# Two post-norm layers on eight cores: a shorter gate chain, first-half heads in front, turned scores ten steps behind

## The chip, the cores and the metric

One Trainium2 chip, all eight cores. A core takes one batch row of 512 tokens, two cores share a row, and each of the two writes two of its four tiles of 128 tokens; no core waits for another. Time is device microseconds (us) of the slowest core. TensorE is called PE, VectorE DVE, ScalarE ACT, GpSimd POOL and SyncE SP. A tile is 128 tokens; "half" means two tiles (256 tokens) of the core's row.

## The reference

```python
x = L0_attn_hidden_states                       # (4, 512, 256)
x = layernorm(x + linear_attention(x))          # 16 heads of 128, 4 key/value heads, elu+1, normalised by a sum
x = layernorm(x + gated_update(x))              # 8 experts: gate by a projected score, the best one's rank-8 update
x = layernorm(x + softmax_attention(x))         # 16 heads of 16
x = layernorm(x + two_of_eight_experts(x))      # silu(gate)*up, plus a low-rank part

# gated_update, cut to what matters
x_diff = x - mean_diff[n]                        # for each expert n
score  = (select_weight[n].T @ (x_diff / norm(x_diff)))**2, summed
gate   = sigmoid(slope[n] * (score - center[n])) # the largest gate picks n
out    = (1 - gate) * x + gate * (bias[n] + degen[n] @ (update[n].T @ (x - debias[n])))
```

## The kernel before, in words

Every engine has its own stream, written out by hand in the order in which it runs, and semaphores join the streams. The order of the code is the order of the work; there is no planner. So where a step stands in a loop of one engine decides what it queues behind there.

**Linear attention (0 to 110 us).** PE projects keys and values, forms the 128x128 states, and folds each head's state with the output weights into a map (`output_map`, L502). In a loop over `i` = 0 to 31 (16 heads of the first half of the tokens, then 16 of the second) `factor` (L521) spreads a head's denominator over the partitions, DVE's `scale` (L1280) multiplies, ACT's `scaled_hi` (L986) and a `scaled_lo` on DVE or POOL split the result into a high and a low part, and `project` (L531) adds its product to the half's output in PSUM. The half's sum is finished by `project(15)` and `project(31)`.

**The gated update of one half (called the gate chain here).** It is spliced into the same loops: `residual` (L1304) adds the input, `stats`, `merge` and POOL's `rstd` give the layer norm, `normalize` (L1324) writes x1 into `xf`; `turn_x1` (L561) transposes x1, `x1T_out` (L995) copies it out, `select` (L567) multiplies it by the 136 columns of `fw` (scores, ranks, mean differences), `projections` (L1340) subtracts constants, `gate_scores` (L1347), `gate_exp` (L1008) and `gate_pick` (L1360) choose the expert, `turn_hm`, `hmT_out` and `update` (L585) form the update, `add_update` (L1375) adds it; a second norm gives x2, which is turned, split into high and low parts and fed to `query_key` (L601).

**Softmax attention (116 to 168 us).** Keys and queries are placed by small matmuls (`place_quad`, L619) into rows per head. A loop over steps `u` handles one head per step: `score` (L672) gives scores whose row maxima DVE takes (`maximum`, L1396); after four heads (a group `G`) `split_maxima`, `turn_max` (L678) and ACT's `shift_out` (L1041) make shifts, which SP moves by two small transfers (L352) into spare rows of the queries; `LAG` = 11 steps behind, `turned_score` (L696) gives scores with keys on the partitions, already shifted, ACT takes exponentials (`exponential`, L1047), and `context` (L702) multiplies them by the values. Each group covers four heads against one half of the keys; `GROUP_TURNS` (L68) gives the order: pairs of (half, group of heads). A group against the second half waits for the gate chain of the second half, whose steps stand at `u` = 0 to 14 of the same loop. When a head group has both halves, `context_out` (L1427) normalises it; `out_project(0)` (L753) needs the first two head groups finished, and its result goes through `add_attention`, a norm and `turn_x3(0)`.

```python
            for u in range(US + LAG + 8):
                v = u - LAG
...
                    mm = score(u, t)
...
                        mm = turned_score(v, t)
...
                if u == 6:
                    turn_x2(1)
                if u == 7:
                    query_key(2)
                if u in BUSY_AT:
                    keep_busy(*BUSY_AT[u])
```

`keep_busy(n, bank)` (L725) is filler: n matmuls of 512 columns whose result nobody reads.

**Experts (168 to 186 us).** Two tiles, each with route, gate, up, turn and down products and the last norm.

## Time and profile before

| what | value |
|---|---|
| median of 3 runs | 188.15 us (187.37 to 188.39) |
| the profiled execution, its own time | 187.4 us |
| its span (slowest core, core 1) | 185.6 us; fastest core 182.0 us |
| busy in the span | PE 88%, DVE 66%, ACT 54%, POOL 26% |
| mean granted TensorE clock of the cores | 0.967 to 0.985 |
| chain that ended last, by engine | PE 63%, DVE 16%, issue 7%, ACT 5%, DMA 5% |

Busy shares are averages over stages with different limits. The profiled execution's time is 1.8 us above its span; the sum of the prediction is made against 187.4 us, since its durations come from that execution. The granted clock is 1.00 for 2.4 GHz and 0.50 for 1.2 GHz.

### The profile page before, as it was taken

The numbers are of one execution on the slowest core, as the hardware profiler recorded it, in microseconds if no ns is written. First come the engines' busy times: TensorE is split into PE (matmuls) and PEld (weight loads), VectorE is DVE, ScalarE is ACT, GpSimd is POOL, SyncE is SP. The second block draws the span as 40 slices with busy tenths as digits, with TensorE's granted clock in tenths as the row PEclk, the third lists the DMA queues.
The fourth block names the chain that finished last, engine by engine and source line by source line (L and its number), as shares of the span: only waits on it lengthen the run. The fifth ranks groups of instructions, "written<-read, shape, count | busy, mean of one in ns | idle before, by whom it ended". The sixth has DMA issues, their size and how long they took to land.

```text
span 185.6 us, 3440 instructions; the slowest of 8 cores (182.0 to 185.6 us)
## 1 busy us (share of the span) xinstructions
PE 162.4 (88%) x1183; PEld 129.7 (70%) x1183; DVE 121.7 (66%) x310; ACT 100.7 (54%) x246; POOL 49.0 (26%) x57
## 2 busy tenths in 40 slices
PE   7839998999998999997894886998899899899981
PEld 5627888997886889886793775765675555557860
DVE  0046995775688758669385556868557999346772
ACT  2044645787785876664545116453278877872220
POOL 2000966699301321256535110022000000010111
PEclk9975999999999999999799999999999999999999
DMA  6889985280000000000000000000000000000001
GB/s 178 232 280 213 282 283 174 106 348 7 0 0 0 4 0 0 4 0 0 2 5 0 0 0 0 4 0 4 0 5 2 2 5 7 2 4 0 0 4 57
DMA packets 5717, 10.26 MB, mean 55 GB/s; under 512 B 1852, under 2 KB 3268, under 8 KB 5572
## 3 DMA queue, kind: packets, MB, share of 16 engines
q1 hardware_dynamic: 5412, 8.99, 15.5%
q10 hardware_dynamic: 288, 1.05, 2.1%
q8 instruction: 10, 0.16, 0.3%
q14 instruction: 7, 0.06, 0.1%
HBM read 9.71 MB, written 0.26 MB: 54 GB/s over the span
## 4 chain that ended last, share of the span: by engine, by line
PE 63%; DVE 16%; issue 7%; ACT 5%; DMA 5%; POOL 1%; SPq 0%; POOLq 0%; DVEq 0%; ACTq 0%
PE bank L482 12%; PE bank L543 7%; DMA xT<-in_xT 5%; PE bank L675 4%; PE bank L513 4%; DVE nmax L1398 4%; PE bank L713 3%; PE bank L448 3%; PE bank L729 3%; PE bank L454 2%; PE bank L451 2%; PE bank L778 2%; PE bank L498 2%; PE bank L465 2%; PE bank L700 2%
## 5 line engine op out<-in xcount | busy, mean ns | idle before, releaser
L1398 DVE TENSOR_REDUCE nmax<-bank 128x2 f32<-128x512 f32 x32 | 21.7, 688 | 5.0 <-PE bank L675 4.6
L383 POOL TENSOR_TENSOR ln_rstd<-ln_mv,half 128x2 f32<-128x2 f32 (+1 forms) x8 | 5.0, 625 | 74.3 <-DVE ln_mv L1321 74.3
L1053 ACT ACTIVATE probs<-bank 128x512 f32<-128x512 f32 x32 | 18.3, 595 | 3.2 <-PE bank L700 2.8
L950 ACT ACTIVATE eq<-bank,bq_neg 128x256 f32<-128x256 f32 x32 | 15.1, 473 | 8.6 <-PE bank L482 7.9
L482 PE MATMUL bank<-xT_hi,wq_lo 128*128 128x256 f32 x64 | 19.5, 304 | 0.0
L1260 DVE SCALAR_TENSOR_TENSOR sq<-bank,bq,eq 128x256 f32<-128x256 f32 x32 | 15.2, 480 | 5.1 <-ACT eq L954 5.1
L482 PE MATMUL bank<-xT_lo,wq_hi 128*128 128x256 f32 x64 | 17.8, 278 | 0.0
L482 PE MATMUL bank<-xT_hi,wq_hi 128*128 128x256 f32 x64 | 17.8, 278 | 0.0
L1284 DVE TENSOR_TENSOR sq<-sq,bank 128x256 f32<-128x256 f32 x32 | 12.6, 408 | 7.8 <-PE bank L527 7.8
L675 PE MATMUL bank<-ks,qs 48*128 48x256 f32 x64 | 14.3, 321 | 2.2 <-DVE nmax L1398 1.3
L675 PEld LDWEIGHTS bank<-ks,qs 48*128 48x128 f32 x64 | 8.9, 185 | 9.2 <-issue 6.7
L365 POOL TENSOR_TENSOR wq_lo<-sq,wq_hi 128x1024 fp32r<-128x1024 f32 x4 | 9.9, 2484 | 20.0 <-ACT wq_hi L966 19.9
L371 POOL TENSOR_TENSOR s_lo<-sq,s_hi 128x256 fp32r<-128x256 f32 x12 | 8.8, 738 | 24.0 <-ACT s_hi L993 23.9
L543 PE MATMUL bank<-m_hi,s_late 128*128 128x256 f32 x64 | 14.4, 298 | 0.0
L700 PE MATMUL bank<-qs,ks 64*128 64x256 f32 x64 | 13.4, 323 | 0.3 <-ACT probs L1053 0.3
L954 ACT ACTIVATE eq<-eq 128x256 f32<-128x256 f32 x32 | 12.8, 407 | 0.1
L482 PEld LDWEIGHTS bank<-xT_hi,wq_lo 128*128 128x128 f32 x64 | 12.0, 188 | 1.0 <-issue 0.4
L482 PEld LDWEIGHTS bank<-xT_lo,wq_hi 128*128 128x128 f32 x64 | 12.0, 188 | 0.2
L482 PEld LDWEIGHTS bank<-xT_hi,wq_hi 128*128 128x128 f32 x64 | 12.0, 188 | 0.0
L371 POOL TENSOR_TENSOR s_late<-sq,s_late 128x256 fp32r<-128x256 f32 x12 | 8.8, 740 | 11.6 <-ACT s_late L993 11.6
L543 PEld LDWEIGHTS bank<-m_hi,s_late 128*128 128x128 f32 x64 | 11.2, 197 | 0.8 <-issue 0.8
L993 ACT ACTIVATE s_hi<-sq 128x256 fp32r<-128x256 f32 x16 | 6.6, 414 | 7.2 <-DVE sq L1284 7.2
(231 smaller groups left out, 438.9 us busy)
## 6 DMA issues: line engine op xcount, KB each, us to landing
sq<-in_wqT SPq DMA_DIRECT2D x4, 512.0 KB, 11.0
wo<-in_woT SPq DMA_DIRECT2D x1, 2048.0 KB, 16.7
raw<-in_wqkv SPq DMA_DIRECT2D x1, 768.0 KB, 5.4
raw<-in_win SPq DMA_DIRECT2D x1, 648.0 KB, 6.7
sq<-in_wkT ACTq DMA_DIRECT2D x1, 512.0 KB, 3.6
xT<-in_xT SPq DMA_DIRECT2D x2, 256.0 KB, 8.7
sq<-in_wvT ACTq DMA_DIRECT2D x1, 512.0 KB, 9.5
x<-in_x SPq DMA_DIRECT2D x1, 512.0 KB, 7.9
```

What stands on the lines that cost most here:

```text
L365: pool.tensor_tensor(wq_lo[:, :, chunk_q(c)], raw_q[:, :, chunk_q(c)], wq_hi[:, :, chunk_q(c)].bitcast(F32), ALU.subtract).then_inc(wq_lo_ ...
L371: pool.tensor_tensor(lo_slot(i), sq[:, n, half_tokens(X)], hi_slot(i).bitcast(F32), ALU.subtract).then_inc(s_lo_ready[1], 1)
L482: mm = pe.matmul(bank[home][:, 0:TH], lhs, rhs, start=m == 0, stop=m == 3 * KD - 1)
L543: mm = pe.matmul(bank_y[X][:, t * D:(t + 1) * D], lhs, rhs, start=n == 0 and m == 0 and t == 0, stop=n == H0 - 1 and m == 2, skip_group_ch ...
L675: return pe.matmul(bank_s[u % 2][:, t * TH:(t + 1) * TH], qs[rows_of(par, ROWS_S), slot, t * P:(t + 1) * P], ks[rows_of(par, ROWS_S), slot ...
L700: return pe.matmul(bank_st[u % 2][:, t * TH:(t + 1) * TH], ks[rows_of(par, ROW_TILE), slot, key], qs[rows_of(par, ROW_TILE), slot, :], sta ...
L950: act.activation(eq[:, i % EXP_RING, :], bank[query_home(i)][:, 0:TH], ACT.Relu, bias=bq_neg[:, h:h + 1], scale=-1.0).then_inc(eq_capped, 1)
L954: act.activation(eq[:, i % EXP_RING, :], eq[:, i % EXP_RING, :], ACT.Exp, scale=-1.0).then_inc(eq_ready, 1)
L1053: act.activation(probs[:, u % PROBS, :], bank_st[u % 2][:, :], ACT.Exp, scale=SCALE1).then_inc(p_ready, 1)
L1260: dve.scalar_tensor_tensor(out=sq[:, n, half_tokens(X)], in0=bank[query_home(i)][:, 0:TH], scalar=bq1[:, h:h + 1], in1=eq[:, i % EXP_RING, ...
L1284: dve.tensor_tensor(sq[:, n, half_tokens(X)], sq[:, n, half_tokens(X)], bank[factor_home(i)][:, 0:TH], ALU.mult).then_inc(scaled, 1)
L1398: dve.tensor_reduce(nmax[:, u // 4, :, u % 4], bank_s[u % 2][:, :].rearrange("p (t n) -> p t n", t=TPH), AX.X, ALU.max, negate=True).then_ ...
```

## The change

- `turn_x1` transposes the raw residual `x` instead of the normalised `xf`, at `i` = 17 instead of 19, and no longer waits for the norm. To make up for it, the columns of `fw` are centred once (one more pair of sums in `constant_sums`, one more DVE operation at the start), and `projections` multiplies by the row's `rstd` in two operations instead of one.
- Gate steps of the first half stand earlier: `select` 20 to 18, `gate_scores` 20 to 18, `gate_pick` 23 to 20, `turn_hm` 26 to 23, `update` 27 to 24, `add_update` from behind the loop to 24; ACT's row sums for the output weights move from this stretch to `u` = 6 to 8 of the attention loop. The second norm of the first half runs tile by tile (three `X2_PARTS` in place of two halves), its `rstd` on POOL ahead of the last low part, and the low parts of heads 30 and 31 go from POOL to DVE. `turn_x2` and `query_key(0)` stand ahead of `project(30)` and `project(31)`.
- `query_key(1)` and `select(1)` move behind the first scores; the gate chain of the second half stands 1 to 4 steps later in the loop. `LAG` is 10, and the four groups against the first half come first. `out_project(0)` stands at `u` = 38.
- Filler: 4, 5 and 4 matmuls in the first gate chain (4 before), 21 in the attention loop (29 before), and it waits for the last denominators.

```diff
-LAG = 11
+LAG = 10
-GROUP_TURNS = ((0, 0), (0, 1), (0, 2), (1, 0), (1, 1), (0, 3), (1, 2), (1, 3))
+GROUP_TURNS = ((0, 0), (0, 1), (0, 2), (0, 3), (1, 0), (1, 1), (1, 2), (1, 3))
...
-            return LO_BY_POOL[i // H0][i % 4]
+            return LO_BY_POOL[i // H0][i % 4] if i < LATE_LO else 0
...
+                if i == 28:
+                    for t in range(TPH):
+                        rstd(2, t, slice(t, t + 1))
...
-                for k in range(KD):
-                    mm = pe.matmul(bank_n[:, 0:W0], ones_pp[:, :], fprod[:, k, :], start=k == 0, stop=k == KD - 1)
+                for i, rows in enumerate((fprod, fw)):
+                    for k in range(KD):
+                        mm = pe.matmul(bank_n[:, i * W0:(i + 1) * W0], ones_pp[:, :], rows[:, k, :], start=k == 0, stop=k == KD - 1)
...
-                take(0)
-                pe.wait_ge(x1_ready, TPH * (X + 1))
-                turn(xf, TPH * X, TPH, 0).then_inc(x1T_done, 1)
+                take(X1_HOMES[X])
+                pe.wait_ge(res_ready, X + 1)
+                turn(x, TPH * X, TPH, X1_HOMES[X]).then_inc(x1T_done, 1)
...
-                if i == 19:
+                if i == 17:
                     turn_x1(0)
-                if i == 20:
+                if i == 18:
+                    keep_busy(4, 5)
                     select(0)
-                if i == 26:
+                if i == 23:
+                    keep_busy(5, 5)
                     turn_hm(0)
-                if i == 27:
+                if i == 24:
                     update(0)
+                if i == 28:
+                    turn_x2(0)
+                    turn_x2(1)
+                if i == 29:
+                    keep_busy(4, 5)
+                    query_key(0)
...
-                if u == 6:
-                    turn_x2(1)
-                if u == 7:
+                if 6 <= u <= 9:
+                    value_part(0, u - 6)
+                if u == 9:
+                    turn_x2(2)
+                if u == 11:
                     query_key(2)
...
-                if u == 9:
+                if u == 13:
                     place_quad(2 * QUAD)
-                if 10 <= u <= 13:
-                    value_part(1, u - 10)
-                if u == 37:
+                if 14 <= u <= 17:
+                    value_part(1, u - 14)
+                if u == 38:
                     out_project(0)
...
-                dve.tensor_tensor(pr[:, :, :], by_k(1)[:, :, 0:W0], over_tiles(fconst[:, :], TPH), ALU.subtract).then_inc(pr_ready, 1)
+                for t in range(TPH):
+                    T_ = TPH * X + t
+                    dve.scalar_tensor_tensor(out=pr[:, t, :], in0=by_k(1)[:, t, 0:W0], scalar=ln[1]["rstd"][:, T_:T_ + 1], in1=fconst[:, :],
+                                             op0=ALU.mult, op1=ALU.subtract).then_inc(pr_ready, 1)
...
+                dve.scalar_tensor_tensor(out=fw[:, :, :], in0=over_tiles(bank_n[:, W0:2 * W0], KD), scalar=-1 / D, in1=fw[:, :, :],
+                                         op0=ALU.mult, op1=ALU.add).then_inc(fconst_ready, 1)
...
-                if i == 20:
+                if i == 18:
                     projections(0)
                     gate_scores(0)
-                if i == 23:
+                if i == 20:
                     gate_pick(0)
-            add_update(0)
-            merge(2, half_tiles(0))
-            normalize(2, 0, xf, xf, range(0, TPH), x2_ready)
+                if i == 24:
+                    add_update(0)
+                if i in (25, 26):
+                    normalize(2, i - 25, xf, xf, (i - 25,), x2_ready)
+                if i in (27, 28):
+                    scaled_lo(i + 3)
...
-BUSY_AT = {1: (7, 5), 3: (5, 2), 5: (4, 1), 6: (3, 1), 8: (6, 5), 10: (1, 6), 12: (1, 1), 14: (2, 1)}
+BUSY_AT = {2: (3, 1), 4: (4, 1), 6: (4, 5), 7: (2, 5), 8: (3, 5), 10: (3, 5), 12: (2, 1)}
```

How the streams read at three places. First DVE, from the pick of the first half's expert on (L1371 and L1402 write `hm`, `sq` are scaled heads, `xf` the normalised half, `ln_mv` mean and variance). Before:

```order
L1371 TENSOR_TENSOR hm<-pr,hm 128x2x64
L1284 TENSOR_TENSOR sq<-sq,bank 128x256 x3
L1381 SCALAR_TENSOR_TENSOR xf<-xf,keep,bank 128x256 x2
L1315 BN_STATS bn_all<-xf 128x6 x2
L1321 BN_AGGR ln_mv<-bn_all 128x2 x2
L1327 TENSOR_SCALAR xf<-xf,ln_mv,ln_rstd 128x256 x2
L1307 TENSOR_TENSOR x<-bank,x 128x512
```

With the change:

```order
L1412 SCALAR_TENSOR_TENSOR xf<-xf,keep,bank 128x256 x2
L1342 BN_STATS bn_all<-xf 128x6
L1348 BN_AGGR ln_mv<-bn_all 128x2
L1342 BN_STATS bn_all<-xf 128x6
L1348 BN_AGGR ln_mv<-bn_all 128x2
L1311 TENSOR_TENSOR sq<-sq,bank 128x256
L1354 TENSOR_SCALAR xf<-xf,ln_mv,ln_rstd 128x256
L1311 TENSOR_TENSOR sq<-sq,bank 128x256
L1354 TENSOR_SCALAR xf<-xf,ln_mv,ln_rstd 128x256
L1317 TENSOR_TENSOR s_late<-sq,s_late 128x256 x2
L1426 TENSOR_TENSOR x2T_lo<-bank,x2T_hi 128x2x128 x2
L1430 TENSOR_TENSOR qk_lo<-bank,qk_hi 128x512
```

The update's addition now stands ahead of the last two scaled heads, and two low parts (L1317) stand ahead of the split of the turned x2. Second ACT, between the squares (L1006, L1025) and the copy of the turned `hm`. Before:

```order
L1006 ACTIVATE squared,ssq<-xf 128x256 x2
L993 ACTIVATE s_hi<-sq 128x256
L1096 ACTIVATE squared,row_sum<-wo 128x256
L993 ACTIVATE s_hi<-sq 128x256
L1010 ACTIVATE gt_e<-gt_zc 128x16
L993 ACTIVATE s_late<-sq 128x256
L1100 ACTIVATE row_mean<-row_sum 128x1
L1102 ACTIVATE wo<-wo,row_mean 128x256
...
L1014 ACTIVATE hmT<-bank 72x256
```

With the change:

```order
L1018 ACTIVATE x1T<-bank 128x512
L1013 ACTIVATE s_late<-sq 128x256
L1025 ACTIVATE squared,ssq<-xf 128x256 x2
L1029 ACTIVATE gt_e<-gt_zc 128x16
L1013 ACTIVATE s_hi<-sq 128x256 x3
L1033 ACTIVATE hmT<-bank 72x256
```

The gate's exponential and the copy of `hm` no longer stand behind row sums and centrings. Third PE, at the loop's end (L700 and L712 are turned scores, L713 and L725 contexts, L760 and L773 the output product, L558 and L571 the turned x3). Before:

```order
L700 MATMUL bank<-qs,ks 128x256 x4
L760 MATMUL bank<-wo,cx 128x256 x2
L700 MATMUL bank<-qs,ks 128x256 x2
L721 MATMUL bank<-ident,ctT 128x128 x2
L700 MATMUL bank<-qs,ks 128x256 x2
L713 MATMUL bank<-probs,v 32x256 x8
L700 MATMUL bank<-qs,ks 128x256 x4
L558 MATMUL bank<-ident,xk 128x128 x2
L700 MATMUL bank<-qs,ks 128x256 x2
```

With the change:

```order
L712 MATMUL bank<-qs,ks 128x256 x2
L725 MATMUL bank<-probs,v 32x256 x8
L773 MATMUL bank<-wo,cx 128x256 x2
L712 MATMUL bank<-qs,ks 128x256 x6
L733 MATMUL bank<-ident,ctT 128x128 x2
L571 MATMUL bank<-ident,xk 128x128 x2
L751 MATMUL bank<-ident,xk 128x128 x2
L725 MATMUL bank<-probs,v 32x256 x8
```

Between the output product and the turned x3 there stood eight turned-score matmuls, a turn and a context; now there stand six turned-score matmuls and a turn, and the turned x3 stands behind all turned scores.

## Rows read from the trace of the kernel before

**Rows 1.** Windows, core 1: us, then busy of each engine, granted clock, DMA.
```profile
90.00:92.00 2.00, 1.96 (x10) 1.69 (x9) 0.42 (x1) 1.41 (x5) 1.59 (x3) 0.54 0.02 4
...
98.00:100.00 2.00, 0.66 (x6) 0.60 (x6) 1.83 (x10) 0.35 (x2) 0.01 (x1) 1.00 0.00 0
```

**Rows 2.** Timeline, 84 to 107: start us, us, engine, line, operation, [idle before].
```profile
84.47 0.68 DVE L1307 TENSOR_TENSOR x<-bank,x 128x512 f32<-128x512 f32 x1
...
86.51 0.41 DVE L1284 TENSOR_TENSOR sq<-sq,bank 128x256 f32<-128x256 f32 x1
...
87.24 1.55 DVE L1327 TENSOR_SCALAR xf<-x,ln_mv,ln_rstd 128x256 f32<-128x256 f32 x2
...
90.53 2.15 PE L573 MATMUL bank<-fw,x1T 128*128 128x136 f32 x8
...
92.72 0.44 DVE L1344 TENSOR_TENSOR pr<-bank,fconst 128x272 f32<-128x272 f32 x1 [1.77 <-PE bank L573]
...
94.84 0.17 DVE L1358 TENSOR_SCALAR gt_zc<-gt_z 128x16 f32<-128x16 f32 x1
...
96.64 0.71 DVE L1363 TENSOR_SCALAR gt_e<-gt_e 128x16 f32<-128x16 f32 x1 [0.57 <-ACT gt_e L1010]
...
99.00 0.29 DVE L1371 TENSOR_TENSOR hm<-pr,hm 128x128 f32<-128x128 f32 x1
...
101.39 0.36 ACT L1014 ACTIVATE hmT<-bank 72x256 f32<-72x256 f32 x1
...
101.89 1.10 PE L590 MATMUL bank<-down,hmT 72*128 72x256 f32 x4 [1.37 <-ACT hmT L1014]
...
105.75 0.73 DVE L1327 TENSOR_SCALAR xf<-xf,ln_mv,ln_rstd 128x256 f32<-128x256 f32 x2 [0.82 <-POOL ln_rstd L383]
```

**Rows 3.** Chain that ended last, in order of time: start us, us, what.
```profile
37.58 0.60 PE bank L552 x4
...
108.96 1.67 PE bank L614 x12
...
111.60 0.59 ACT qk_hi L1023
...
113.50 0.70 DVE qk_lo L1394
...
114.44 0.76 PE bank L633 x15
...
116.03 0.51 PE bank L675 x4
...
134.58 0.74 PE bank L633 x16
```

**Rows 4.** Timeline: the second half's residual and filler matmuls.
```profile
106.40 0.68 DVE L1307 TENSOR_TENSOR x<-bank,x 128x512 f32<-128x512 f32 x1
...
117.98 1.78 PE L729 MATMUL bank<-m_hi 128*128 128x512 f32 x7
```

**Rows 5.** Timeline: weighted values of groups, output product, x3.
```profile
141.68 1.07 PE L713 MATMUL bank<-probs,v 128*32 128x256 f32 x16
...
159.95 1.07 PE L713 MATMUL bank<-probs,v 128*32 128x256 f32 x16
...
161.38 1.13 PE L760 MATMUL bank<-wo,cx 128*128 128x256 f32 x4
...
164.41 0.41 DVE L1327 TENSOR_SCALAR xk<-xk,ln_mv,ln_rstd 128x256 f32<-128x256 f32 x1
...
167.18 1.07 PE L713 MATMUL bank<-probs,v 128*32 128x256 f32 x16
```

**Rows 6.** Timeline: a group's maxima copied, and the step five later.
```profile
147.84 0.36 ACT L1045 ACTIVATE sh<-bank 8x256 fp32r<-8x256 f32 x1
...
151.41 0.35 PE L675 MATMUL bank<-ks,qs 48*128 48x256 f32 x1 [0.28 <-DVE nmax L1398]
```

**Rows 7.** Windows, core 1: last tenth in which its two transfers moved bytes.
```profile
150.20:150.30 0.10, 0.10 (x3) 0.10 (x4) 0.10 (x2) 0.10 (x1) 0.00 (x0) 1.00 0.07 21
```

More of the change, by code:

```diff
@@ L589, in update, with turn_x2 @@
                 for t in range(TPH):
-                    mm = pe.matmul(by_k(1)[:, t, :], hmT[:, t * P:(t + 1) * P], down0[:, :], start=True, stop=True)
-                mm.then_inc(up_done, 1)
-                last_read[1] = (r2_ready, TPH * (X + 1))
-            def turn_x2(X):
-                home = X2_HOMES[X]
+                    take(UPDATE_HOMES[X][t])
+                    pe.matmul(bank[UPDATE_HOMES[X][t]][:, 0:D], hmT[:, t * P:(t + 1) * P], down0[:, :], start=True, stop=True).then_inc(up_done, 1)
+                    last_read[UPDATE_HOMES[X][t]] = (r2_ready, TPH * X + t + 1)
+            def turn_x2(n):
+                home, t0, tiles = X2_PARTS[n]
                 take(home)
-                pe.wait_ge(x2_ready, TPH * (X + 1))
-                turn(xf, TPH * X, TPH, home).then_inc(x2T_done, 1)
-                last_read[home] = (x2T_lo_ready, X + 1)
+                pe.wait_ge(x2_ready, t0 + tiles)
+                turn(xf, t0, tiles, home).then_inc(x2T_done, 1)
+                last_read[home] = (x2T_lo_ready, n + 1)
             def query_key(i):
@@ L898, in _ @@
                     turn_max(G)
+                if u == 0:
+                    select(1)
                 if u == 1:
-                    value(0)
-                if u == 2:
+                    query_key(1)
+                if u == 3:
+                    place_quad(QUAD)
+                if u == 4:
                     turn_hm(1)
-                if u == 3:
+                if u == 5:
                     update(1)
-                    place_quad(QUAD)
-                if u == 6:
-                    turn_x2(1)
-                if u == 7:
+                if 6 <= u <= 9:
[3 more added lines that the diff above has]
+                if u == 11:
                     query_key(2)
@@ L996, in x1T_out @@
                 act.wait_ge(x1T_done, X + 1)
-                if X:
-                    act.wait_ge(pr_done, X)
-                act.activation(x1T[:, :, :], by_k(0), ACT.Copy).then_inc(x1T_ready, 1)
+                act.wait_ge(*((pr_done, X) if X else (place_ready, 1)))
+                act.activation(x1T[:, :, :], by_k(X1_HOMES[X]), ACT.Copy).then_inc(x1T_ready, 1)
             def squares(X):
@@ L1206, in _ @@
                     rescale_exp(GROUP_TURNS[G][1])
-                if u == 1:
+                if u in (3, 4, 5, 6):
+                    placed_out(u + 1)
+                if u == 4:
                     hmT_out(1)
-                if u == 3:
-                    placed_out(4)
-                    placed_out(5)
-                if u == 4:
+                if u == 9:
+                    x2T_out(2)
+                if u == 10:
                     value_out(0)
-                    placed_out(6)
-                    placed_out(7)
+                if u == 11:
+                    qk_out(2)
+                if u == 13:
+                    placed_out(8)
+                    placed_out(9)
+                    placed_out(10)
+                if u == 14:
+                    placed_out(11)
+                if u == 18:
+                    value_out(1)
                 if u == 6:
-                    x2T_out(1)
+                    sum_rows(0)
+                    sum_rows(1)
                 if u == 7:
-                    qk_out(2)
-                if 9 <= u <= 12:
-                    placed_out(u - 1)
-                if u == 14:
-                    value_out(1)
+                    sum_rows(2)
+                    centre_rows(0)
+                if u == 8:
+                    centre_rows(1)
+                    centre_rows(2)
                 if u == US + LAG:
@@ L1581, in _ @@
                     scale(i + LOOK)
-                if i + LOOK - 1 < HALVES * H0 and not lo_by_pool(i + LOOK - 1):
+                if i + LOOK - 1 < LATE_LO and not lo_by_pool(i + LOOK - 1):
                     scaled_lo(i + LOOK - 1)
@@ L1609, in _ @@
             merge(1, half_tiles(1))
[L1610 removed]
+            maximum(0)
             normalize(1, 1, xf, x, range(TPH, NT), x1_ready)
[L1612 to L1617 removed]
             for u in range(US + LAG + 10):
@@ L1626, in _ @@
                     context_out(G)
-                if u in (19, 23, 31, 39):
-                    rescale((19, 23, 31, 39).index(u))
+                if u in (23, 27, 31, 35):
+                    rescale((u - 23) // 4)
+                if u == 0:
+                    projections(1)
+                    gate_scores(1)
                 if u == 2:
+                    qk_rest(1)
+                    gate_pick(1)
+                if u == 5:
                     add_update(1)
-                    merge(2, half_tiles(1))
-                if u == 4:
-                    normalize(2, 1, xf, xf, range(TPH, NT), x2_ready)
-                if u == 6:
-                    x2T_rest(1)
-                if u == 7:
+                if u == 8:
+                    normalize(2, 2, xf, xf, range(TPH, NT), x2_ready)
+                if u == 10:
+                    x2T_rest(2)
+                if u == 12:
                     qk_rest(2)
-                if u == 37:
+                if u == 38:
                     add_attention()
-                if u == 39:
+                if u == 40:
                     normalize(3, 0, xk, xk, (0,), x3_ready)
+                if u == 42:
+                    x3T_rest(0)
                 if u == 43:
-                    x3T_rest(0)
-                if u == 44:
                     route_top(0)
```

107 lines of the change are left out of this document (53 added, 54 removed).

## The prediction

> **What bounds the kernel now.** I read the chain of waits first, then the timeline and windows of the stretches where the chain leaves PE. Until the last query product PE works almost without a gap, and only an added matmul counts there. From 84 to 116 us it is a latency chain: the gate chain of the first half passes DVE, ACT, POOL and PE in turn, and PE is a third busy in 98 to 100 us [rows 1]. The residual starts at 84.47, the first query/key product at 108.96 and the first score at 116.03 [rows 2, 3]. From 116 to 142 us scores run between the gate chain of the second half, which starts at its residual (106.40) and ends where its keys are placed (134.58) [rows 3, 4]. From the first context at 141.68 the loop turns over in about 3.65 us for four heads: five groups from 141.68 to 159.95 [rows 5]. PE sets that pace. Then comes a tail of 18.4 us behind the last context at 167.18 [rows 5].
>
> **a. Start to first score.** Now the residual's four transposes need no norm. ACT copies them (0.59, as a copy of this size in [rows 3]) before 88.0, and the projections (2.15 at a granted clock of 0.54, so about 1.1 at full clock) end by 89.1 [rows 1, 2]. DVE is free about then too: its normalisation ends at 88.79 and one scaled head (0.4, the L1284 row) follows [rows 2]. So the gate starts at 89.2, where it started at 92.7. From there:
>
> - Projections to clipped gate input: 92.72 to 95.01 was 2.3 [rows 2]. Two operations now replace one of 0.44; their price lies between 0.44 and twice that, and I take 0.65, since each has half the elements. 91.7.
> - Exponential to `hm`: formerly three scaled heads and an ACT queue of row sums stood between 95.01 and 96.64; now two scaled heads (0.8). 92.5. The pick took 96.64 to 99.29, 2.65, with a first operation of 0.71 where one of the same shape takes 0.17 [rows 2]. POOL was splitting heads then. I take 2.2 with bounds 2.1 and 2.7. 94.7.
> - `hm` to its turned copy: 99.29 to 101.75, 2.5, of which ACT's row sums held most [rows 2]. Now a transpose, one scaled head and one high part stand before it: 1.2. 95.9.
> - Update: 1.1 [rows 2], behind one projection already issued. 97.2.
> - Second norm to x2: 102.99 to 106.48, 3.5 [rows 2]. By tiles the second tile's power on POOL still ends the chain, and two scaled heads of 0.4 stand between. I take 3.4. 100.6.
> - x2 to the query/key product: 106.48 to 108.96, 2.5. The two low parts moved from POOL to DVE stand ahead of the split (0.4 each) and the split is in two pieces, but transposes and copies of the first tile run under the norm of the second. PE has one projection and four filler matmuls (0.25 each [rows 4]) to do. 2.0. 102.6.
> - Product 1.67, copy 0.59, low part 0.70, placing 0.76 [rows 3], keys and queries out 0.85 (as 115.19 to 116.03), gaps 0.3: 107.5.
>
> Before, the last item took 7.1, because the copy stood behind x1T's and the placing behind the second product, the turned x1 and `select`. The first score comes at 107.5 in place of 116.03: **-8.5**.
>
> **b. First score to first context.** Before 116.03 to 141.68, 25.7 [rows 3, 5]. The second half's residual now stands behind the first product's split on DVE, at 105.8 in place of 106.40, so this chain hardly starts earlier. Before, 28.2 passed from its residual to its placing. It loses the norm ahead of the transposes and, with 21 filler matmuls for 29, 2.0 of PE; its steps stand later in the loop, where each waits for the maxima of the steps ahead of it. Following the streams I get the placing at 131.2 and the first context, one step behind it, at 132.5: 25.0 after the first score, **-0.7**. Bounds: -2 if no step waits on DVE, +2.1 if the chain takes its 28.2 again.
>
> **c. First context to the sixth.** 18.3 before. The four value parts of the second half now fall behind the first context: three matmuls each, twelve took 1.67 [rows 3], so 1.7. ACT has the four key copies in front of its exponentials there; one copy of 128x512 takes 0.59 [rows 3], the cost lies between 0 and 2.4, and I take 0.6 since ACT has about 0.5 to spare in each group. **+2.3**.
>
> **d. The end of the loop.** `out_project(0)` began at 161.38, its x3 was ready at 164.82, and the last context began at 167.18 [rows 5]. Now the product waits for the context of the seventh group. From the sixth context (159.95), followed through the streams with exponentials of 0.6 (as ACT's copies of this size) between turned scores: seventh context 163.4, product 164.4 to 165.4, x3 ready 2.3 later (as before: 162.51 to 164.82), at 167.8. PE then turns x3 and the attention residual (0.4 and 0.65), and the last context begins at 168.9: **+1.7**. Bounds 0 (x3 hidden after all) and 2.1. Route and gate behind it are unchanged.
>
> **e. Constant sums.** As many matmuls again as at 37.58, 0.60 in a stretch where PE has no gap [rows 3]: **+0.6**. DVE's centring of `fw` (one operation of 128x272, 0.44 by [rows 2]) stands where DVE waits for ACT. Were that cover gone, it would cost its 0.44. The row sums moved on ACT cost 0: they now stand at steps 6 to 8, where ACT has only key copies, and their user is 30 steps off. Ten steps instead of eleven: in b.
>
> Sum: -8.5 - 0.7 + 2.3 + 1.7 + 0.6 = **-4.6**, 187.4 to 182.8 for an execution like the profiled one. The median of the runs is 0.75 above that execution, so 188.15 becomes **183.5**.
>
> **Two rules against the traces.** POOL and DVE: the normalisation at 87.24 took 1.55 for two tiles beside POOL's low parts, the one at 105.75 with POOL idle 0.73 [rows 2]. The Trainium skill (SBUF — State Buffer, section "SBUF: two separate sides") says that VectorE and GpSimd share one port pair, which whoever starts first holds for its whole instruction, and that a DVE operation with two SBUF inputs is shut out too. By that rule the pick, now right behind two scaled heads whose low parts POOL takes, would meet it twice; by the excess of [rows 2], 0.54 each, that is 1.1, of which my 2.2 holds 0.1, and the median would be 184.5 in place of 183.5, within the range. TensorE's clock is the rival below.
>
> **Rivals.**
>
> 1. *The second half's chain takes the place.* It starts only 0.6 earlier. If it again takes 28.2, its placing comes at 134.0, 2.8 later than in b, and all behind it moves: 186.3. For it: three of its steps stand later in the loop, behind more maxima. Against: less filler, no norm ahead. Chance 0.20.
>
> 2. *The clock falls elsewhere.* On core 1 the granted clock was 0.54 in 90 to 92 us, right behind the normalisation for which PE had waited; 1.2 instead of 2.4 GHz made the projections cost 2.15 [rows 1, 2], 1.1 too much, and slowed the heads behind them by about 0.4. I assume that it stays up. If it falls in the gate chain and once more in the score loop, where filler shrinks by 8 of 29, that is 1.5 twice: 186.5. For it: PE still waits between fillers. Against: at 98 to 100 PE was busy 0.66 of 2 us and the clock stayed at 1.00 [rows 1]. The Trainium skill (TensorE: Matmul & The Clock Gate, section "What's actually happening") has the clock throttled by default and released by activity; by that rule, less filler speaks for this rival. Chance 0.15.
>
> 3. *The shifts come late, and the kernel is slower.* A group's maxima are copied until 148.20, and its transfers last moved bytes at 150.3 [rows 6, 7], 2.1 later. The turned scores that need them stood six steps behind the turn, now five: 151.41 in this group [rows 6]. Slack 1.1. If the two transfers took over 3.2, each of seven groups would wait for the excess on PE; at 3.9 the gain is gone, and at 4.1 it is 183.5 + 7 x 0.9 = 189.8 against 188.15 before. For it: five steps are shorter where no scores run. Against: all transfers in the trace take about this. Chance 0.04.
>
> 4. *The first half's chain is even shorter,* or DVE never holds the second: b at its bound and c without ACT's share, 181.6. Chance 0.10.
>
> The forecast itself 0.51. It stretches from 182 to 185.5 by the bounds of the pick (0.5), of c (+1.8) and of d (-1.7, +0.4). The range is 181.5 to 186.8: it takes in rivals 1, 2 and most of 4.
>
> A measurement of this kernel tells about 0.5% from no change, 0.9 us. Faster: forecast, 1, 2 and 4, less their upper edges, 0.91. Same 0.04, slower 0.05.
>
> **What would show it.** a: the first score near 107.5 to 108, the projections of the first half about 1.1 at granted clock 1.00, the turned `hm` copied within 1.3 of `hm`. b: second residual near 106, its keys placed near 131. c: groups of four at 3.65 once values are done. d: PE idle about a microsecond ahead of the turned x3. e: eight passes for the constant sums. The prediction is wrong if the first score comes after 111, if the placing comes after 133, or if turned scores wait for SP's transfers.

## The result: 211.8 us, 11.6% slower, at half clock through most of the score loop

| | before | after |
|---|---|---|
| median of 5 runs | 187.78 us (186.92 to 188.39) | 211.82 us (207.89 to 215.29) |
| ratio, with its 95% interval (see below) | | 1.1156 (1.1087 to 1.1225) |
| profiled execution, span of its slowest core | 187.4 us, 185.6 (core 1) | 207.9 us, 206.1 (core 0) |
| mean granted TensorE clock of the cores | 0.967 to 0.985 | 0.851 to 0.904 |
| median span of a core over all runs | 183.6 us (its runs beside `cover`) | 203.7 us |

The forecast was 183.5, faster. The experiments ran on other chips, where the kernel before took 187.5 to 187.7. Ratios here leave out the runs in which one die ran longer at a lower granted clock and those over 1.5% above the fastest of their kernel, which makes 1.1156 of the medians' 1.128; and the first measurements of `swap`, `lag11`, `before_lag10` and `cover_swap` fell on a chip that held two to eight of its cores at 0.81 whatever the kernel (before: 200.5), so each was repeated on another, as `_b`.

**The first part went as forecast.** Timeline of after, core 1: residual, gate, `hm`, update, query/key product, first score:

```profile
81.52 0.68 DVE L1334 TENSOR_TENSOR x<-bank,x 128x512 f32<-128x512 f32 x1
...
86.26 0.63 DVE L1374 SCALAR_TENSOR_TENSOR pr<-bank,ln_rstd,fconst 128x136 f32<-128x136 f32 x2
...
92.20 0.29 DVE L1402 TENSOR_TENSOR hm<-pr,hm 128x128 f32<-128x128 f32 x1
...
93.70 1.05 PE L603 MATMUL bank<-down,hmT 72*128 72x256 f32 x4
...
100.04 0.28 PE L626 MATMUL bank<-x2T_hi,wqkv_lo 128*128 128x256 f32 x1
...
104.95 0.47 PE L687 MATMUL bank<-ks,qs 48*128 48x256 f32 x2 [0.26 <-issue]
```

From the residual to the first score 23.43 us pass, where it was 116.03 - 84.47 = 31.56 [rows 2, 3]: 8.1 less (forecast 8.5).

**Then the clock goes.** Windows of after, core 1 (window, its length, busy of PE, PEld, DVE, ACT and POOL, then the granted clock, DMA share and GB/s):

```profile
124.00:128.00 4.00, 4.00 (x25) 3.05 (x23) 2.45 (x6) 2.42 (x5) 0.00 (x0) 1.00 0.02 6
128.00:132.00 4.00, 2.66 (x28) 1.73 (x26) 2.19 (x4) 2.38 (x6) 0.00 (x0) 0.92 0.01 2
132.00:136.00 4.00, 3.40 (x21) 1.90 (x22) 0.00 (x0) 2.00 (x4) 0.00 (x0) 0.50 0.00 0
...
160.00:164.00 4.00, 3.23 (x17) 2.23 (x17) 2.99 (x9) 1.98 (x4) 0.00 (x0) 0.50 0.01 4
...
180.00:184.00 4.00, 3.32 (x14) 2.18 (x13) 1.87 (x6) 1.71 (x4) 0.56 (x1) 0.50 0.00 0
184.00:188.00 4.00, 4.00 (x32) 2.69 (x32) 1.42 (x7) 0.90 (x4) 0.00 (x0) 0.76 0.00 0
```

The clock is 1.00 (2.4 GHz) until 131, then 0.50 (1.2 GHz) in every window of 4 us from 132 to 184. On core 1 it comes back at 186, behind the last turned score (182.5); on core 0, which ended last, it falls at 114 and comes back at 172. By such windows on all cores, seven have at least 36 us at 0.50, core 3 has 24. In the trace of before no core is below 1.00 between 124 and 180 us. The falls come behind pauses of PE; the timeline of after, core 1, has four at full clock (idle time in brackets):

```profile
111.21 0.39 PE L645 MATMUL bank<-qk_hi,place 32*128 32x256 f32 x4 [0.74 <-issue]
...
113.27 0.39 PE L594 MATMUL bank<-ident,hm 128*72 128x128 f32 x2 [0.88 <-DVE hm L1402]
...
129.96 0.39 PE L645 MATMUL bank<-qk_hi,place 32*128 32x256 f32 x4 [0.72 <-ACT sh L1065]
...
132.60 1.93 PE L725 MATMUL bank<-probs,v 128*32 128x256 f32 x16 [1.22 <-ACT ks L1049]
```

Core 0 has the same first two, and its clock fell behind them; that of core 1 fell at 131.4, behind the third and as the fourth began. That the pauses cause the falls is so far read only from their place in time. In the trace of before a group of four heads took 3.61 to 3.78 from context to context. First score, first context and later contexts on core 0 of after:

```profile
104.92 0.47 PE L687 MATMUL bank<-ks,qs 48*128 48x256 f32 x2 [0.25 <-issue]
...
143.72 1.93 PE L725 MATMUL bank<-probs,v 128*32 128x256 f32 x16 [0.74 <-ACT ks L1049]
...
154.68 1.93 PE L725 MATMUL bank<-probs,v 128*32 128x256 f32 x16
...
161.86 1.93 PE L725 MATMUL bank<-probs,v 128*32 128x256 f32 x16
...
178.75 1.07 PE L725 MATMUL bank<-probs,v 128*32 128x256 f32 x16
...
182.21 1.07 PE L725 MATMUL bank<-probs,v 128*32 128x256 f32 x16
...
187.58 1.07 PE L725 MATMUL bank<-probs,v 128*32 128x256 f32 x16
```

A group takes 7.18 at half clock. The whole difference of the slowest cores, 20.5 us of span, sits in four stretches (core 0 of after against core 1 of before): to the first score -11.1 (116.03 to 104.92; against the same core of before it is -7.6), first score to first context +13.2 (38.8 for 25.65), to the sixth context (178.75) +16.8 (35.03 for 18.27), to the eighth +1.6 (8.83 for 7.23), and nothing behind it.

**What else is different in the loop.** Here are one step's score (L675) and turned score (L700) before, on core 1, and then the same pair (L687, L712) after, both at clock 1.00:

```profile
153.69 0.38 PE L675 MATMUL bank<-ks,qs 48*128 48x256 f32 x1
153.70 0.38 PE L700 MATMUL bank<-qs,ks 64*128 64x256 f32 x1
153.91 0.28 PE L675 MATMUL bank<-ks,qs 48*128 48x256 f32 x1
153.92 0.39 PE L700 MATMUL bank<-qs,ks 64*128 64x256 f32 x2
```

```profile
126.86 0.38 PE L687 MATMUL bank<-ks,qs 48*128 48x256 f32 x1
127.08 0.28 PE L712 MATMUL bank<-qs,ks 64*128 64x256 f32 x1
127.20 0.28 PE L687 MATMUL bank<-ks,qs 48*128 48x256 f32 x1
127.32 0.28 PE L712 MATMUL bank<-qs,ks 64*128 64x256 f32 x1
```

Before, score and turned score start within 0.01 us of each other; after, each starts 0.12 to 0.22 behind the one ahead. A head's keys lie in rows 0 to 63 or 64 to 127 by its parity (`rows_of(par, ...)` in `score` and `turned_score`). Eleven steps apart the two heads of a step have opposite parities, ten steps apart the same. The Trainium skill (TensorE: Matmul & The Clock Gate, section "Part 3: Packing small matmuls — row/col tiling") says that matmuls on different row groups run at the same time in the array. The rows above agree.

### The profile page after: what moved, and what is told of

It reads as the page before. It is cut to its first block, busy times and chain, and to the rows that moved or that the text cites. A ratio compares the mean times of both kernels' runs of the same rounds, so it can differ in the third digit from the quotient of the medians.

```text
span 206.1 us, 3473 instructions; the slowest of 8 cores (199.4 to 206.1 us)
## 1 busy us (share of the span) xinstructions
PE 186.8 (91%) x1188; PEld 146.0 (71%) x1188; DVE 122.2 (59%) x316; ACT 102.5 (50%) x247; POOL 48.8 (24%) x56
## 3 DMA queue, kind: packets, MB, share of 16 engines
q10 hardware_dynamic: 288, 1.05, 2.1%
## 4 chain that ended last, share of the span: by engine, by line
PE 73%; DVE 12%; issue 4%; DMA 4%; ACT 4%; POOL 1%; SPq 0%; POOLq 0%; DVEq 0%; ACTq 0%
PE bank L494 11%; PE bank L687 8%; PE bank L555 8%; PE bank L725 6%; PE bank L712 5%; PE bank L742 4%; DMA xT<-in_xT 4%; PE bank L525 4%; PE bank L660 3%; PE bank L466 2%; PE bank L626 2%; PE bank L791 2%; PE bank L510 2%; PE bank L477 2%; PE bank L460 2%
## 5 line engine op out<-in xcount | busy, mean ns | idle before, releaser
L393 POOL TENSOR_TENSOR ln_rstd<-ln_mv,half 128x1 f32<-128x1 f32 (+1 forms) x9 | 5.5, 607 | 96.7 <-DVE ln_mv L1348 96.7
L687 PE MATMUL bank<-ks,qs 48*128 48x256 f32 x64 | 24.1, 452 | 2.6 <-ACT probs L1073 2.3
L687 PEld LDWEIGHTS bank<-ks,qs 48*128 48x128 f32 x64 | 14.9, 276 | 14.6 <-issue 7.9
L712 PE MATMUL bank<-qs,ks 64*128 64x256 f32 x64 | 18.5, 374 | 2.0 <-ACT probs L1073 2.0
L712 PEld LDWEIGHTS bank<-qs,ks 64*128 64x128 f32 x64 | 13.9, 271 | 3.8 <-ACT probs L1073 3.1
L381 POOL TENSOR_TENSOR s_lo<-sq,s_hi 128x256 fp32r<-128x256 f32 x12 | 8.7, 736 | 25.4 <-ACT s_hi L1013 25.3
L555 PE MATMUL bank<-m_hi,s_late 128*128 128x256 f32 x64 | 13.9, 286 | 0.0
L742 PE MATMUL bank<-m_hi 128*128 128x512 f32 x34 | 13.2, 515 | 0.0
L725 PE MATMUL bank<-probs,v 128*32 128x256 f32 x128 | 12.0, 509 | 0.7 <-ACT ks L1049 0.7
```

Of the source, the lines that this page charges most:

```text
L555: mm = pe.matmul(bank_y[X][:, t * D:(t + 1) * D], lhs, rhs, start=n == 0 and m == 0 and t == 0, stop=n == H0 - 1 and m == 2, skip_group_ch ...
L687: return pe.matmul(bank_s[u % 2][:, t * TH:(t + 1) * TH], qs[rows_of(par, ROWS_S), slot, t * P:(t + 1) * P], ks[rows_of(par, ROWS_S), slot ...
L712: return pe.matmul(bank_st[u % 2][:, t * TH:(t + 1) * TH], ks[rows_of(par, ROW_TILE), slot, key], qs[rows_of(par, ROW_TILE), slot, :], sta ...
L725: mm = pe.matmul(bank_c[32 * j:32 * j + 32, 0:TH], v1[:, TPH * X + t, 4 * g + j, :], probs[:, (4 * G + j) % PROBS, t * TH:(t + 1) * TH], s ...
L742: pe.matmul(bank[home][:, :], m_hi[:, 0, 0:P], m_hi[:, 1, :], start=True, stop=True)
```

## Experiments

Theories: **1**, pauses drop the clock and the score loop can't bring it back. **2**, PE works too densely and is slowed for that. **3**, the new order of the groups. **4**, a lag of ten puts score and turned score on the same rows. **5**, ten steps are too few for shifts or exponentials.

### Filler at the pauses, in the loop, and none

`cover` fills the four pauses:

```diff
+                if u in COVER:
+                    keep_busy(*COVER[u])
                 G, r = divmod(u - LAG - 4, 4)
...
-BUSY_AT = {2: (3, 1), 4: (4, 1), 6: (4, 5), 7: (2, 5), 8: (3, 5), 10: (3, 5), 12: (2, 1)}
+BUSY_AT = {2: (3, 1), 4: (4, 1), 6: (4, 5), 7: (2, 5), 8: (3, 5), 10: (3, 5), 12: (2, 1), 13: (3, 1)}
+COVER = {3: (3, 5), 4: (3, 1), 14: (3, 0)}
```

> The changed kernel with twelve more filler matmuls, three ahead of each of the four places where PE pauses (0.74, 0.88, 0.72 and 1.22 us on core 1): before the second placing, before the turned hm, before the placing of the second half's keys and before the first context. Theory 1 (pauses drop the clock, and the score loop cannot bring it back once it is at 1.2 GHz, while filler can): the clock stays at 1.00 on most or all cores, first context near 132.5, 183 to 187 us. Theory 2 (the clock is taken away because PE works too densely from 84 to 128 us, 3.7 to 4.0 of 4 against 2.6 to 3.2 before): more filler makes it fall sooner, 211 to 216. Theory 3 (the new order of the attention loop itself cannot hold the clock, pauses or not): it falls behind the first context, 203 to 211.

201.2 us (199.3 to 215.4), where no theory had put it. The clock now holds past the first context (132 to 134) on all eight cores, and then falls in the loop on all of them, between 142 and 152. Windows of `cover`, core 1:

```profile
140.00:144.00 4.00, 3.24 (x36) 2.25 (x36) 3.34 (x9) 3.14 (x8) 0.00 (x0) 1.00 0.00 1
144.00:148.00 4.00, 3.10 (x32) 2.08 (x28) 2.95 (x10) 2.54 (x7) 0.00 (x0) 1.00 0.01 2
148.00:152.00 4.00, 3.23 (x26) 1.86 (x25) 1.86 (x7) 2.06 (x4) 0.00 (x0) 0.52 0.02 6
152.00:156.00 4.00, 4.00 (x24) 2.50 (x27) 2.39 (x5) 1.67 (x4) 0.00 (x0) 0.50 0.02 5
```

It comes back on seven cores only between 173 and 184, when the last turned score is done or nearly (169.5 to 173.5 on cores 1 to 3); core 4 has it back within 5 us. The largest pause there is 0.76 once per group (`probs`). So pauses in the gate chain are part of it, not all: the loop itself loses the clock, as theory 3 had it, though later. Theory 2 is refuted (more filler, longer at full clock), theory 1 in its simple form too.

`bursts` adds six filler matmuls at steps 20, 24, 28, 32 and 36 (`keep_busy(6, 0)` behind `BUSY_AT`):

> The changed kernel with six filler matmuls at each of five steps (20, 24, 28, 32, 36) of the attention loop, where the clock was 0.50 on six of eight cores; nothing is done to the pauses. At full clock the thirty cost 30 x 0.22 = 6.6 us. Theory 1: the clock still falls where it did, but comes back at the first or second burst, groups of four take 3.65 + 1.3 from there: 193 to 201. Theory 2: it stays at 0.50 and the bursts cost up to 13 us: 215 to 225. Theory 3: it comes back with a burst and falls again behind it, each time: 203 to 212.

207.1 us (206.6 to 221.5). The time is in the range of theory 3 (203 to 212), but the clock did what theory 1 said; theory 1's time (193 to 201) missed. The first burst, and the windows around it, on core 3:

```profile
146.75 2.74 PE L742 MATMUL bank<-m_hi 128*128 128x512 f32 x6
...
144.00:148.00 4.00, 4.00 (x27) 2.39 (x20) 1.58 (x7) 2.39 (x5) 0.00 (x0) 0.50 0.02 5
148.00:152.00 4.00, 4.00 (x28) 2.59 (x31) 2.18 (x5) 1.60 (x4) 0.00 (x0) 0.85 0.00 0
152.00:156.00 4.00, 4.00 (x31) 2.60 (x24) 2.84 (x10) 2.12 (x6) 0.00 (x0) 1.00 0.01 2
```

The clock returned between 148 and 159 on the seven cores where it was down, on each of them while its first burst ran (146.2 to 160.2), and stayed until 172 on all eight; but the thirty matmuls, which start 0.22 to 0.43 apart, cost most of what that gave. One burst alone was not tried.

`after_nofill` and `before_nofill` set `BUSY_AT = {}` in the changed kernel and in the one before:

> The changed kernel without the 21 filler matmuls of the attention loop (4.6 us of PE at full clock). Theory 1: the clock falls on all cores in the first pauses, 107 to 118 us, and stays at 0.50 until the scores end: 208 to 218. Theory 2: PE works less densely, the clock falls later or not at all: 183 to 200. Theory 3: falls behind the first context as before, 205 to 212.

> The kernel before without the 29 filler matmuls of its attention loop, else untouched (eleven steps, old order of groups). Theory 1: the clock falls between 118 and 136 us and stays at 0.50 through the loop here too: 203 to 215. Theory 2: no fall, 184 to 188. Theory 3: it falls in the gate chain of the second half and comes back by itself in the loop, 187 to 193.

210.0 us (209.7 to 212.1; ratio to before 1.123, 1.115 to 1.131), and 191.3 us (190.5 to 192.6; 1.022, 1.015 to 1.028). The first time lies in the ranges of theory 1 (208 to 218) and of theory 3, though one core held the clock through most of its loop. The second is the telling one: both my favoured expectation (203 to 215) and theory 2 missed it, and theory 3's (187 to 193, a fall in the gate chain and a return in the loop) held. Without filler the clock of the kernel before falls on every core between 112 and 121, and comes back by itself in its own loop, between 145 and 155, and holds there. Windows of `before_nofill`, core 1:

```profile
140.00:144.00 4.00, 3.62 (x28) 2.02 (x26) 2.14 (x7) 2.04 (x5) 0.00 (x0) 0.50 0.01 2
144.00:148.00 4.00, 3.99 (x40) 2.47 (x36) 2.79 (x6) 3.00 (x7) 0.00 (x0) 0.73 0.00 1
148.00:152.00 4.00, 3.57 (x44) 1.95 (x36) 3.70 (x12) 3.01 (x7) 0.00 (x0) 1.00 0.02 6
```

All eight cores are at 1.00 from 156 on. So one loop regains the clock and the other mostly doesn't, though PE is no less busy in the second (3.23 to 4.00 of 4 at 0.50, against 3.62 and 3.99 above). That left the order of the groups, the number of steps, and what it does to the pairs.

### Pairs, steps and order

`swap` keeps ten steps and takes the heads of a group as 0, 1, 3, 2, which makes a step's two heads of opposite parity again:

```diff
+TURN = (0, 1, 3, 2)
...
-            h = 4 * g + u % 4
+            h = 4 * g + TURN[u % 4]
```

(with the same table for the places of `probs` and `nmax`). `lag11` sets `LAG = 11` and moves `out_project(0)`, its norm, `turn_x3(0)` and the route one step later; `before_lag10` sets `LAG = 10` in the kernel before; `cover_swap` is `cover` with `TURN`.

> The changed kernel, still ten steps behind, with the heads of each group taken in the order 0, 1, 3, 2, so that a step's score and its turned score, ten steps older, come from heads of opposite parity and lie on different halves of PE's rows, as they did before with eleven; amount and order of everything else is unchanged. In the trace of before such pairs start together (147.79 and 147.79), in that of the change one behind the other. Theory 4 (a lag of ten puts both on the same 64 rows; one at a time they leave half of PE idle, and such a loop neither holds nor regains the clock): pairs start together again, the clock may still fall at the pauses at 110 to 116 and 129 to 133 us but is 1.00 again by about 150, 184 to 190 us. Theory 3 (order of the groups) and theory 5 (ten steps are too few, for the shifts or the exponentials): clock and time stay, 203 to 212.

> The changed kernel with the turned scores eleven steps behind again and the product of the output weights, its norm, the turned x3 and the route one step later with them; the order of the groups and all else as changed. Theory 4: parities differ, the pairs start together, 185 to 191 us. Theory 5 (ten steps are too few): the same. Theory 3 (the order of the groups): 203 to 213.

> The kernel before with ten steps in place of eleven and nothing else. Theory 4: scores and turned scores lie on the same rows, the loop runs serially, the clock falls in the loop on all cores, around 140 to 155 us, and returns when the scores end: 198 to 208. Theory 3 (order of groups) and theory 1 (the pauses of the new gate chain): 187 to 189, the clock at 1.00. Theory 5: slower, with waits of the turned scores for SP or ACT at a granted clock of 1.00.

> Both at once: the changed kernel with heads in the order 0, 1, 3, 2 and with the twelve filler matmuls ahead of the four pauses. Theory 4: the clock stays at 1.00 throughout on nearly all cores, and the time is what the forecast's terms give, 181.5 to 185. Theories 3 and 5: as with the filler alone, 199 to 203.

> The kernel with eleven steps once more, on another chip, to be compared with undisturbed runs: theory 4: the clock falls at the pauses but comes back by itself within the value products or the first groups, 185 to 191 us; theory 3: 203 to 213.

> Ten steps with heads in the order 0, 1, 3, 2 and twelve filler matmuls, once more: theory 4: 181.5 to 185 us; the second group onwards at 4.1 to 4.3 as on the undisturbed core before, against 3.65 with eleven steps, for two to three groups. Theories 3 and 5: 199 to 203.

> The kernel before with ten steps once more: theory 4: the clock falls in the loop at about 140 to 160 us on all cores and stays down until the scores end, 196 to 206 us; theories 1 and 3: 187 to 189.

> Ten steps with heads in the order 0, 1, 3, 2 and the changed kernel's own filler, once more. Theory 4 (pairs on different row halves): the clock falls at 110 to 116 us or at 129 to 133 as in the changed kernel, but is 1.00 again at the latest by the second group of four, 186 to 192 us. If ten steps themselves were the cause: 203 to 212.

| kernel | time, median (range) | median span of a core |
|---|---|---|
| after | 211.8 (207.9 to 215.3) | 203.7 |
| `swap_b`: ten, in pairs | 205.1 (192.4 to 206.2) | 187.4 |
| `cover`: filler | 201.2 (199.3 to 215.4) | 193.5 |
| `cover_swap_b`: filler and pairs | 186.2 (183.1 to 188.0) | 180.9 |
| `lag11_b`: eleven, in pairs | 191.2 (189.3 to 193.2), ratio 1.028 (1.023 to 1.033) | 186.6 |
| `before_lag10_b`: ten, one at a time | 202.4 (194.7 to 204.4) | 191.2 |
| before | 187.5 to 187.7 | 183.6 to 183.9 |

On the chip of the first measurements, where before took 200.5, `swap` took 208.1, `lag11` 200.6, `before_lag10` 219.8 and `cover_swap` 200.7.

The changed kernel and `swap` differ only in the order of the heads in a group, and by it in which rows the matmuls of a step use. A typical core gains 16.3 us by it; with the filler in place, 12.7. The fastest runs differ the same way (207.9 and 192.4; 199.3 and 183.1). That is what theory 4 said of a core. Of the kernel's time it said 186 to 192, and there it missed: in five of six runs of `swap_b` one or two cores were long (195 to 204 us), and the slowest core is the time. Pairs make a return of the clock likely, not certain, at ten steps. At eleven none of 48 cores was over 191.4. `cover_swap_b` missed its 181.5 to 185 as well: on core 4, the longest of its profiled execution (184.6), the clock falls in the loop, from 163 to 170, while the other seven hold it from 100 to 176. Windows of `cover_swap_b`, core 1, show about the same PE busy share as `cover` above, at a clock that stays:

```profile
144.00:148.00 4.00, 3.01 (x38) 1.71 (x35) 3.26 (x10) 2.87 (x8) 0.00 (x0) 1.00 0.01 2
148.00:152.00 4.00, 3.25 (x34) 1.92 (x34) 3.26 (x10) 2.86 (x7) 0.00 (x0) 1.00 0.04 10
```

Theory 3 is refuted as the cause: `lag11_b` keeps the new order and takes 191.2. `before_lag10_b` makes the kernel before 15 us slower by one number (7 in its fastest run). But its profiled execution (194.7) is milder than expected: the clock falls in the loop on four cores at about 144 and returns within 3 to 11 us, and the other four hold it at one matmul at a time, and core 2, one of them, has the pause behind `probs` once a group (0.77) that `cover` has (0.76). What decides between such a core and one of `cover`, where all eight fell and seven stayed down, I can't tell from these runs.

### The version that is faster than both, and two more lags

`lag11_cover` is `lag11` with nine of the twelve filler matmuls:

```diff
+BUSY_AT = {2: (3, 1), 4: (4, 1), 6: (4, 5), 7: (2, 5), 8: (3, 5), 10: (3, 5), 12: (2, 1), 13: (3, 1)}
+COVER = {3: (3, 5), 4: (3, 1)}
```

> The changed kernel with eleven steps (product, norm and turned x3 one step later with them) and nine filler matmuls ahead of three pauses. Theory 4 (same rows of PE): pairs run together, the clock stays at 1.00 on undisturbed cores, groups of four take 3.65 as before, where with the heads swapped at ten steps they took 4.1 to 4.3: 182 to 184 us, the forecast. Theory 1 alone (pauses) gives the same. If the order of the groups costs anything of its own, 185 or more.

183.3 us (183.1 to 199.3), as expected; ratio to before 0.979 (0.976 to 0.983), clock 1.00 on every core from 100 to 176. Timeline of core 3, the slowest, at contexts and output product:

```profile
134.64 1.07 PE L725 MATMUL bank<-probs,v 128*32 128x256 f32 x16 [0.68 <-ACT probs L1075]
...
139.59 1.07 PE L725 MATMUL bank<-probs,v 128*32 128x256 f32 x16
...
143.21 1.07 PE L725 MATMUL bank<-probs,v 128*32 128x256 f32 x16
...
154.05 1.07 PE L725 MATMUL bank<-probs,v 128*32 128x256 f32 x16
...
157.52 1.07 PE L725 MATMUL bank<-probs,v 128*32 128x256 f32 x16
...
158.52 1.13 PE L773 MATMUL bank<-wo,cx 128*128 128x256 f32 x4
...
162.89 1.07 PE L725 MATMUL bank<-probs,v 128*32 128x256 f32 x16
```

`half_pairs` is this kernel with `TURN`, which at eleven steps breaks two pairs of four; `lag9_cover` has nine steps, with the keys of the second half placed one step earlier, and the output product, norm and turned x3 too.

> Eleven steps and nine more filler matmuls (183.3 us), but heads in the order 0, 1, 3, 2, so that in two steps of four the score and the turned score lie on the same rows of PE. Theory 4: groups of four take about 4.0 us at full clock, between 3.62 in pairs and 4.42 one at a time, and the clock falls in the loop on some cores: 185 to 196. If the number of steps is what matters, nothing changes: 183.3.

> Nine steps with the same filler (the keys of the second half are placed one step earlier, since the first context needs their bank). Theory 4: nine is odd, pairs run together and the clock stays at 1.00: 182 to 186 us. Theory 5 (too few steps): turned scores wait for SP's transfers or for ACT by one step, 0.9 us in each of seven groups: 188 to 191. If any shorter lag loses the clock: 203 or more.

185.2 us (184.8 to 186.8; ratio 0.988, 0.981 to 0.995) and 196.9 us (195.5 to 207.4). In `half_pairs` the clock falls in the loop on two cores, at 161, for 7 us. `lag9_cover` goes against theory 4, which expected 182 to 186 with the clock at 1.00, since nine is odd: opposite halves are not enough. Where the clock is 1.00, a group of four takes (from context to context, single cores of each trace):

| steps | in pairs | half | one at a time |
|---|---|---|---|
| 11 | 3.62 (`lag11_cover`) | 3.81 (`half_pairs`) | |
| 10 | 4.27 (`swap_b`) | | 4.42 (`before_lag10_b`, `cover`) |
| 9 | 4.70 (`lag9_cover`) | | |

So at full clock all pairs missing cost 0.15 us in a group at ten steps (two missing cost 0.19 at eleven, where I had expected 0.4), and the shorter lag 0.65; theory 5 was right in this part. At nine steps the reason is in the trace of core 4: the copied maxima and the step that needs their transfers,

```profile
135.82 0.37 ACT L1067 ACTIVATE sh<-bank 8x256 fp32r<-8x256 f32 x1 [0.69 <-PE bank L694]
...
138.67 0.35 PE L687 MATMUL bank<-ks,qs 48*128 48x256 f32 x1 [0.39 <-DMA qs<-sh]
```

2.5 us apart, with PE waiting for the DMA: my third rival, one step further on. On core 0 PE is busy 2.4 to 3.1 of 4 us there, and the clock falls on every core of this kernel too, in pairs and all. At ten the waits are others: 0.76 behind `probs` once a group in `cover`, 0.57 behind `nmax` and 0.43 without a releaser in `cover_swap_b`. One thing that could make them: at ten steps `turn_max` and `turn_context` fall on the same step, at eleven on two. That was not tried.

## Why the prediction was wrong

**Two steps failed.** The first is the sentence "Ten steps instead of eleven: in b." I priced the lag as a distance and looked only at what has to be ready by then (rival 3). Its parity was in the code and in the trace of before: L675 and L700 begin at the same time in every step there that has both. The second is the price of a fall of the clock in rival 2, "1.5 twice", under the assumption that the clock stays up. One change at a time: `lag11_cover` takes 183.3 us; without its nine filler matmuls at the pauses (`lag11_b`) it is 191.2, and with ten steps as well (after) 211.8. Of these 28.5 us, 20.6 hang on the lag and 7.9 on the pauses. So with eleven steps, too, and its own filler the changed kernel is slower than before (ratio 1.028) and above the forecast range, which ended at 186.8.

- **The rate of the groups.** c and d took 3.65 a group on. At ten steps and full clock it is 4.42, 0.8 more in each group that has scores beside it.
- **The clock.** Rival 2 had the right event, with the price of a short one. In the trace of before every fall from 84 us on was over in about 4 us, and I took that for a property of the clock. In the changed gate chain it was not so even with pairs. Windows of `lag11_b`, core 1, whose clock fell at 114:

```profile
116.00:120.00 4.00, 4.00 (x12) 2.71 (x11) 2.84 (x8) 3.29 (x13) 0.21 (x1) 0.50 0.01 2
...
128.00:132.00 4.00, 4.00 (x16) 2.70 (x14) 1.72 (x3) 1.46 (x3) 0.00 (x0) 0.50 0.01 2
132.00:136.00 4.00, 4.00 (x23) 3.25 (x22) 1.47 (x4) 1.47 (x3) 0.00 (x0) 0.71 0.02 4
```

  Five of its cores stay down until 129 to 135, and a typical core is 6.9 us longer for the pauses (186.6 against 179.7). With ten steps the loop adds 17.1 (203.7): five of the eight cores of after get the clock back only behind their last turned score, the other three 6 to 13 us ahead of it. I gave a fall 0.15, and no case held "and does not come back", so the range ended at 186.8.
- **The size of the rivals.** The case on the slower side was the transfers at 0.04. It didn't occur at ten steps, and does at nine.

The Trainium skill's rule, weighed in the prediction, that activity releases the clock (TensorE: Matmul & The Clock Gate, section "What's actually happening"), was read with PE's busy share as activity. Read so, the traces do not agree with it: PE was busy 3.2 to 4.0 of 4 at 0.50 for 52 us on core 1 of after (part of it because matmuls take longer at that clock: 1.93 for the sixteen of a group's context in place of 1.07), and 3.0 of 4 at 1.00 in `cover_swap_b`.

**The terms**, where the clock is 1.00:

- a, to the first score, forecast -8.5: -8.1 from the residual on core 1, and 107.15 against 116.03, -8.9, between the slowest cores of `lag11_cover` and before. Right as a sum, and most of its steps: the gate starts 4.74 behind the residual (forecast 4.7), `hm` is ready 6.2 later (5.5), its turned copy 1.05 later (1.2), update to product 5.3 (5.4), product to score 4.9 (4.9). The pick in it took 2.8 (89.70 to 92.49), beyond its bounds of 2.1 to 2.7. Two of its operations, 0.17 and 0.18 in the trace of before, took 0.37 and 0.66 while POOL split heads; core 1 of after:

```profile
90.00 1.43 POOL L381 TENSOR_TENSOR s_lo<-sq,s_hi 128x256 fp32r<-128x256 f32 x2 [2.55 <-ACT s_hi L1013]
...
90.81 0.66 DVE L1363 TENSOR_TENSOR gt_key<-gt_eq,rank 128x16 f32<-128x16 f32 x1
```

  The excess is 0.7, where the term held 0.1 and the prediction's estimate for both meetings was 1.1.
- b, forecast -0.7: 104.95 to 132.60 on core 1 of after is 27.65 for 25.65, **+2.0**, and +1.8 in `lag11_cover`. Residual to placing took 26.9 (103.11 to 129.96), between my 25.4 and rival 1's 28.2, and the first context came 2.6 behind the placing, not 1.3: it waits for four key copies on ACT. Within the bound of +2.1, wrong as a value.
- c, forecast +2.3: 134.64 to 154.05 in `lag11_cover` is 19.4 for 18.3, +1.1. In the changed kernel itself it was +16.8.
- d, forecast +1.7: 8.84 for 7.23, +1.6, and the same in after, with PE idle 0.47 ahead of the turned x3, where I had expected about a microsecond. Right as a value.
- e: L565 has eight passes in 1.05 for 0.60, +0.45 (forecast +0.6).

For `lag11_cover` the four stretches -8.9, +1.8, +1.1 and +1.6 (e lies in the first) sum to -4.4; its span is 4.3 shorter, and it takes 183.3. That 183.3 lies so near the forecast of 183.5 is in part luck: b was 2.5 too low, c 1.2 too high and a and e together 1.0 too high, and these nearly cancel. The forecast's own stretch, 182 to 185.5, is also narrower than the bounds named for it, which add up to 181.8 to 186.2. So the sum over latencies fits a kernel with eleven steps and a little more filler; the kernel that was to be predicted is another.

## What to carry to other kernels

Where two streams of half-height matmuls are interleaved, the distance between them decides which rows of PE they use: before changing a lag by one, look in the timeline whether such matmuls start together, and whether they still will. Read from a trace not only where the clock falls but what brings it back, since a fall costs what the work behind it makes of it. Put filler into pauses of PE ahead of such a loop. In the slow loop six matmuls in a row brought the clock back too, but thirty cost most of the gain. A typical core and the slowest of eight are different measurements: a change that leaves one core in eight at half clock has gained nothing.

## What was not expected of the hardware

- PE was busy 3.2 to 4.0 of every 4 us, many of its matmuls of 48 and 64 rows, one at a time, and stayed at 1.2 GHz for 52 us (core 1 of after). On core 0 it was 4.00 of 4 busy from 116 to 140 us, 14 filler matmuls and 24 products of 128 rows among them, and stayed down as well. In `bursts` the clock rose on all seven cores while their first six filler matmuls in a row ran (core 3: at 149.2). The runs show which programs keep it, not a rule that says when.
- Two matmuls of 48 and 64 rows on different halves start within 0.01 us and take 0.38 each, as one alone does.
- The same program falls on different cores at different places: core 0 of after at 114, core 1 at 131, with the same pauses ahead of it within 0.01 us (0.74, then 0.89 and 0.88).
